# Running the experts' second layer only for gate-kept pairs, in 23 slots, and filling six banks per row in the next layer

**Profile.** How to read it: one execution, slowest core, us unless ns; L and a number is a source line. 1 busy time by engine, 2 the same in 40 slices (tenths; PEclk the granted TensorE clock), 3 DMA queues, 4 the chain that set the end, 5 groups by cost and what they waited for, 6 DMA issues and landing times.

```text
span 1563.3 us, 19651 instructions
## 1 busy us (share of the span) xinstructions
PE 1461.0 (93%) x6703; PEld 1152.6 (74%) x6703; DVE 881.7 (56%) x1456; ACT 497.9 (32%) x849; POOL 389.5 (25%) x526
## 2 busy tenths in 40 slices
PE   6989999999999999999999999859999988999995
PEld 4668787887887887878878778736666657878884
DVE  7676513234234234223354746668999865996654
ACT  7760312122122122213232211125555543332220
POOL 1001000100100001002100202278888852442111
PEclk9999899999999999999999999979999999999998
DMA  2011212114114112126432101167777762100111
GB/s 110 1 68 41 81 55 81 54 47 154 54 47 154 54 47 108 47 108 236 182 121 62 49 12 41 54 203 251 247 249 252 238 188 80 41 27 28 41 41 48
DMA packets 52126, 156.38 MB, mean 100 GB/s; under 512 B 7840, under 2 KB 8352, under 8 KB 49248
## 3 DMA queue, kind: packets, MB, share of 16 engines
q1 hardware_dynamic: 33104, 93.41, 17.4%
q0 software_dynamic: 18960, 62.14, 11.9%
HBM read 124.07 MB, written 31.46 MB: 99 GB/s over the span
## 4 chain that ended last, share of the span: by engine, by line
PE 75%; DVE 7%; POOL 7%; DMA 5%; issue 3%; ACT 2%; SPq 0%; DVEq 0%; ACTq 0%; POOLq 0%
PE banks L1854 15%; PE banks L1856 15%; PE banks L1855 15%; PE banks L1919 12%; PE banks L1842 3%; PE banks L1806 3%; PE banks L1952 3%; DMA gathered<-x_table,src_index 3%; POOL gathered L745 2%; POOL gathered_more L745 2%; DMA gathered_more<-x_table,src_index 2%; DVE banks L1547 2%; POOL edge_attr_split L736 2%; PE banks L1717 1%; PE banks L2046 1%
## 5 line engine op out<-in xcount | busy, mean ns | idle before, releaser
L1854 PE MATMUL banks<-w_first,x_agg_split 128*128 128x512 f32 x400 | 161.3, 403 | 4.5 <-DVE x_agg_split L1467 2.5
L1855 PE MATMUL banks<-w_first,x_agg_split 128*128 128x512 f32 x400 | 157.5, 394 | 0.0
L1856 PE MATMUL banks<-w_first,x_agg_split 128*128 128x512 f32 x400 | 157.3, 393 | 0.0
L701 POOL DMA_DIRECT2D g_spill<-g_out x40 | 21.9, 547 | 495.1 <-DVE r_out L1350 464.4
L1854 PE MATMUL banks<-w_hi,split 128*128 128x512 f32 x320 | 131.8, 412 | 11.0 <-DVE split L1591 5.9
L1854 PE MATMUL banks<-w_second,h_transposed 128*128 128x512 f32 x320 | 125.6, 393 | 6.9 <-DVE h_transposed L1339 6.9
L1856 PE MATMUL banks<-w_hi,split 128*128 128x512 f32 x320 | 127.1, 397 | 0.0
L1855 PE MATMUL banks<-w_lo,split 128*128 128x512 f32 x320 | 127.0, 397 | 0.0
L1855 PE MATMUL banks<-w_second,h_transposed 128*128 128x512 f32 x320 | 125.3, 392 | 0.0
L1856 PE MATMUL banks<-w_second,h_transposed 128*128 128x512 f32 x320 | 125.2, 391 | 0.0
L1345 DVE TENSOR_TENSOR h_nodes<-banks,bias_first 128x512 f32<-128x512 f32 x40 | 27.6, 691 | 145.5 <-PE banks L1856 137.2
(11 more groups left out here) (241 smaller groups left out, 3254.5 us busy)
## 6 DMA issues: line engine op xcount, KB each, us to landing
w_stage<-in_w_dram SPq DMA_DIRECT2D x8, 2048.0 KB, 8.2
g_spill<-g_out POOLq DMA_DIRECT2D x40, 256.0 KB, 2.3
r_spill<-r_out POOLq DMA_DIRECT2D x40, 256.0 KB, 2.6
g_raw<-g_spill SPq DMA_DIRECT2D x8, 1280.0 KB, 8.6
r_ring<-r_spill SPq DMA_DIRECT2D x40, 256.0 KB, 2.7
edge_attr_raw<-in_edge_attr_dram SPq DMA_DIRECT2D x40, 256.0 KB, 2.7
w_raw<-in_w_dram SPq DMA_DIRECT2D x32, 256.0 KB, 3.9
x_for_residual<-x_spill SPq DMA_DIRECT2D x20, 256.0 KB, 2.6
```

The source lines that it names most:

```text
L1854: nc.tensor.matmul(out, xh[:, c], wh[:, k, :], start=start and k == 0, stop=False)
L1855: nc.tensor.matmul(out, xh[:, c], wl[:, k, :], start=False, stop=False)
L1856: last = nc.tensor.matmul(out, xl[:, c], wh[:, k, :], start=False, stop=stop and k == KT - 1)
```

**Starting point.**

| What | Value |
|---|---|
| time, median of 3 runs (lowest, highest) | 1562.07 us (1556.59, 1565.57) |
| profiled execution: its own time, its span | 1564.97 us, 1563.3 us |
| busy: PE, PEld, DVE, ACT, POOL | 1461.0, 1152.6, 881.7, 497.9, 389.5 us |
| granted clock of TensorE, mean | 0.973 |
| chain that ended last, by engine | PE 75%; DVE 7%; POOL 7%; DMA 5%; issue 3%; ACT 2% |
| HBM read, written | 124.07 MB, 31.46 MB |

**Computes.**

```python
def sage_conv(h, W_l, b_l, W_r):
    aggr = segment_sum(h[src], dst) * inv_deg
    return aggr @ W_l + b_l + h @ W_r
gates = softmax(x @ gate_W + gate_b)
top_v, top_i = top_k(gates, 2)               # two of four experts per node
for e in range(4):
    h = x
    for l in range(2):
        h = relu(sage_conv(h, Wl[e, l], bl[e, l], Wr[e, l]))
    expert_outs.append(h)
out = sum over the two chosen experts of h * top_v
# third layer
h = x @ W_self + (segment_sum(x[src], dst) / deg) @ W_neigh + bias   # then two norms
```

**Patch.** Every expert now runs its ten first-layer tiles and then aggregates the hidden rows themselves. Both the hidden rows and their aggregates go to DRAM tables. The gate's choice is turned into ranks by matmuls and integer steps, so that each kept (node, expert) pair has a place in one of 23 slots of 128 rows, a slot holding one expert. Per slot, two indirect DMAs gather the rows, TensorE transposes them and multiplies by the second layer's two matrices, whose position is read into registers; bias and ReLU follow, and the slot is stored. Each node then gathers its two rows back and adds them with the gate's weights. In the third layer, six aggregation tiles are filled together as each input row comes, and the four others afterwards.

```diff
@@ TensorE
+            for e in range(NE):
+                for n in range(NT):
+                    first_layer(e * NT + n)
+                for n in range(NT):
+                    aggregate_hidden(e * NT + n)
...
+            def slot_transpose(s_):
+                pe.wait_ge(slot_gathered_h[s_ % 2], 16 * (s_ // 2 + 1))
...
+                need(pe, hidden_split, s_ - 1)
                 for k in range(KT):
-                    last = nc.tensor.transpose(psum_bank[2][:, P * k:P * (k + 1)], h_nodes[:, k * P:(k + 1) * P], ident[:])
+                    last = nc.tensor.transpose(psum_bank[s_ % 2][:, P * k:P * (k + 1)], slot_gathered[:, 0, k * P:(k + 1) * P], ident[:])
                 last.then_inc(hidden_rows_transposed, 1)
-            def second_layer(m, new=None):
...
+                pe.wait_ge(slot_gathered_agg[s_ % 2], 16 * (s_ // 2 + 1))
+                need(pe, slot_agg_split, s_ - 1)
+                for k in range(KT):
+                    last = nc.tensor.transpose(psum_bank[2 + s_ % 2][:, P * k:P * (k + 1)], slot_gathered[:, 1, k * P:(k + 1) * P], ident[:])
+                last.then_inc(slot_agg_transposed, 1)
+            def slot_product(s_, places):
+                out_ = psum_bank[4 + s_ % 2]
+                need(pe, slot_biased, s_ - 1)
+                for x, mat, ready, first in ((0, 1, hidden_split, True), (1, 0, slot_agg_split, False)):
...
+                    pe.wait_ge(ready, s_ + 1)
+                    for k in range(KT):
+                        c = slice(k * P, (k + 1) * P)
+                        hi, lo = (w_routed[mat][:, bass.ds(places[mat], 1), (half * KT + k) * D:(half * KT + k + 1) * D].rearrange("p a f -> p (a f)") for half in (0, 1))
+                        nc.tensor.matmul(out_, slot_split[:, x, 0, c], hi, start=first and k == 0, stop=False)
+                        nc.tensor.matmul(out_, slot_split[:, x, 0, c], lo, start=False, stop=False)
+                        last = nc.tensor.matmul(out_, slot_split[:, x, 1, c], hi, start=False, stop=not first and k == KT - 1)
+                    last.then_inc(slot_h_used if first else second_linear_done, 1)
+            slot_transpose(0)
+            for s_ in range(SLOTS):
+                places = [pe.value_load(slot_place[0:1, i, s_:s_ + 1], min_val=0, max_val=NE - 1) for i in (0, 1)]
+                if s_ + 1 < SLOTS:
+                    slot_transpose(s_ + 1)
+                slot_product(s_, places)
+            for k in range(NT):
+                pe.wait_ge(features_ready, F_L2 + k + 1)
+                for n in range(EARLY):
+                    for half in (0, 1):
+                        last = nc.tensor.matmul(psum_bank[2 + n], adj_src_dst[:, k, n * P:(n + 1) * P], g2[:, half, k], ...)
...
-            for n in range(NT):
-                if n >= 1:
-                    l2_transpose(n - 1)
...
-                if n >= 1:
-                    l2_linear(n - 1)
+            l2_transpose(0)
+            l2_aggregate(6)
+            l2_aggregate(7)
+            l2_transpose(1)
+            l2_linear(0)
+            l2_aggregate(8)
+            l2_transpose(2)
+            l2_linear(1)
+            l2_aggregate(9)
+            for n in range(3, NT):
+                l2_transpose(n)
+                l2_linear(n - 1)
@@ GpSimd
+            for s_ in range(SLOTS):
...
+                need(g, hidden_rows_transposed, s_)
+                g.indirect_dma_start(slot_gathered[:, 0], None, h_rows[:, :], ...)
...
+                need(g, slot_agg_transposed, s_)
+                g.indirect_dma_start(slot_gathered[:, 1], None, agg_rows[0:upto * NP, :], ...)
+            g.wait_ge(slot_out_stored, 16 * SLOTS)
+            for n in range(3):
+                gather_back(n)
+            for n in range(NT):
+                rstd(n, n % 2, N_L1)
+                if n + 3 < NT:
+                    gather_back(n + 3)
@@ ScalarE, per slot
+                a.wait_ge(hidden_rows_transposed, s_ + 1)
+                need(a, slot_h_used, s_)
+                nc.scalar.activation(slot_split[:, 0, 0], psum_bank[s_ % 2], ACT.Relu).then_inc(hidden_hi, 1)
+                a.wait_ge(slot_agg_transposed, s_ + 1)
+                need(a, second_linear_done, s_)
+                nc.scalar.copy(slot_split[:, 1, 0], psum_bank[2 + s_ % 2]).then_inc(slot_agg_hi, 1)
@@ VectorE, per slot, and per node tile after the slots
+                place = v.value_load(slot_place[0:1, 0, s_:s_ + 1], min_val=0, max_val=NE - 1)
+                v.wait_ge(second_linear_done, s_ + 1)
+                need(v, slot_out_stored, 16 * s_)
+                nc.vector.tensor_tensor(slot_out[:], psum_bank[4 + s_ % 2], bias1_second[:, bass.ds(place, 1)]..., ALU.add).then_inc(slot_biased, 1)
...
+            for n in range(NT):
+                gated(n)
+                x1_stats(n)
+                if n >= 1:
+                    x2_norm(n - 1)
+                if n >= 2:
+                    x2_lo(n - 2)
```

More of the change, by code:

```diff
@@ L49 @@
 AHEAD = 3
+SLOTS = (2 * NP + NE * (P - 1)) // P
+PLACE = ((0, 1, 2, 3), (2, 3, 0, 1))
+EARLY = 6
 EPS = 1e-5
@@ L280, in build @@
[L280 to L284, removed]
+        w_stage2 = at(X_AT, "w_stage2", [P, KT, D])
+        h_split = at(G_AT, "h_split", [P, 2, NT, D], F32R)
+        ROUTE = XSP_AT + 4096
+        earlier = at(ROUTE, "earlier", [P, P])
+        all_ones = at(ROUTE + 512, "all_ones", [P, P])
+        chosen = at(ROUTE + 1024, "chosen", [P, NT, NE])
@@ new lines, in build @@
+        w_routed_raw = [at(ADJ2_AT + i * MAT, f"w_routed_raw_{i}", [P, KT * D]) for i in range(4 * NE)]
+        SLOT_AT = ADJ2_AT + 4 * NE * MAT
+        slot_gathered = at(SLOT_AT, "slot_gathered", [P, 2, D])
+        slot_split = at(SLOT_AT + 4096, "slot_split", [P, 2, 2, D], F32R)
+        slot_out = at(SLOT_AT + 12288, "slot_out", [P, D])
+        bias1_second = at(XSP_AT, "bias1_second", [P, NE, D])
+        assert SLOT_AT + 14336 <= SMALL_AT
+        g2 = at(ADJ2_AT, "g2", [P, 2, NT, D], F32R)
@@ L471, in build @@
         hidden_split = sem("hidden_split")
[L472 to L482, removed]
+        x1_reloaded = [sem(f"x1_reloaded_{i}") for i in range(2)]
+        gated_added = sem("gated_added")
         w2_loaded = sem("w2_loaded")
@@ L551, in _ @@
[L551 to L561, removed]
@@ new lines, in load_routed @@
+            def load_routed(q):
+                e, i = divmod(q, 2)
+                need(sp, routed_weights_loaded[q % 2], 16 * (q // 2))
+                sp.dma_start(w_routed_raw[2 * (NE * i + PLACE[i][e]) + 1][:], w1[e, 1, :, i].rearrange("p k f -> p (k f)")).then_inc(
+                    routed_weights_loaded[q % 2], 16)
+            sp.wait_ge(x1_spilled, 16 * NT // 2)
+            sp.wait_ge(features_ready, F_L1 + NT)
+            sp.wait_ge(node_rows_transposed, T_L1 + NT)
+            load_first(0, 0)
@@ new lines, in _ @@
+            load_first(0, 1)
+            sp.wait_ge(aggregated, A_L1 + NT)
+            sp.dma_start(bias1_first[:], b1[0, 0].partition_broadcast(P)).then_inc(expert_bias_first_loaded, 16)
+            sp.wait_ge(route_constants, 5)
+            sp.dma_start(slot_table.rearrange("(p s) a -> p (s a)", p=P), no_rows[:]).then_inc(slot_table_cleared, 16)
+            for e in range(NE):
+                if e + 1 < NE:
+                    load_first(e + 1, 0)
+                for n in range(NT):
+                    store_h(e * NT + n)
+                if e + 1 < NE:
+                    sp.wait_ge(ex_h_ready, (e + 1) * NT)
+                    sp.dma_start(bias1_first[:], b1[e + 1, 0].partition_broadcast(P)).then_inc(expert_bias_first_loaded, 16)
+                else:
+                    sp.wait_ge(first_linear_done, R_EX + NE * NT)
+                    sp.wait_ge(features_ready, F_EX + NE * NT)
+                    for i in (0, 1):
+                        sp.wait_ge(h_stored[i], 16 * NE * NT // 2)
+                    for q in range(5):
+                        load_routed(q)
+                for n in range(NT):
+                    store_agg(e * NT + n)
+                    if n == 1 and e + 1 < NE:
+                        load_first(e + 1, 1)
+                if e == 2:
+                    sp.wait_ge(slot_table_written, 16 * 2 * NT)
+                    sp.dma_start(slot_rows[:], slot_table.rearrange("(p s) a -> p (s a)", p=P)).then_inc(slot_rows_loaded, 16)
@@ new lines, in _ @@
+            sp.wait_ge(aggregated, A_EX + NE * NT)
+            for q in range(5, 2 * NE):
+                load_routed(q)
+            for i in (0, 1):
+                sp.wait_ge(agg_stored[i], 16 * NE * NT // 2)
+            sp.wait_ge(places_ready, 1)
+            for e in range(NE):
+                sp.dma_start(bias1_second[:, e],
+                             b1[e, 1].partition_broadcast(P)).then_inc(expert_bias_first_loaded, 16)
+            slot_out_rows = slot_outputs.rearrange("(p s) f -> p s f", p=P)
@@ new lines, in _ @@
+            for s_ in range(SLOTS):
+                sp.wait_ge(slot_out_ready, s_ + 1)
```

(234 more changed lines are left out.)

552 lines of the change are left out of this document (279 added, 273 removed).

**Effect.** Run time went down by 3.4%.

The changed kernel takes 1509.11 us (median of 4 runs, 1503.71 to 1511.84), against 1561.41 us for the kernel before: a ratio of 0.966, with a 95% interval of 0.962 to 0.970. It is 52 us faster. The profiled execution took 1509.9 us of span against 1563.3, a difference of 53.4 us.

The account below looks back on a forecast made before the run. The prediction took TensorE to bound the kernel where the change acts. From 1562 us it took off 89 for less TensorE work, added 25 for the slots and 32 for the third layer: 1530 us, range 1493 to 1566.

Parts of the forecast that it names:

- TensorE's work falls by 89 us: Experts' layer 2: 40 tiles become 23 slots, matmuls 218 to 125 us, transposes 24.0 to 28 us, saving 89 us.
- Gathers and register loads lose 25 us, at 7.8 us a slot: Experts' layer 2: single-buffered gathers and two TensorE register loads make a slot 7.8 us against 6.7 of work, losing 25 us.
- The third layer costs 32 us more: Layer 2 of the net no longer overlaps with its input and VectorE becomes the limit: 32 us more than before.
- the two estimates given for it: Net's layer 2 input, run in series: 15 us before the first row and 4.5 us per row.
- VectorE, at 7.2 us a row, becomes the limit of the layer's tail: Net's layer 2: VectorE, 7.2 us of each 10.86 us row, becomes the limit, with no aggregation left to hide it.
- The strongest way to the other side: Expert slots: loads and landings add up, gaps lower the clock, slots take 10.5 us; 1592 us, slower (chance of slower 0.18).

**Why the prediction was right, and where a term was off.**

The forecast was 1530 us, faster, with a range of 1493 to 1566 us; measured were 1509 us. The main cause was named rightly and is shown: layer 2 of the experts runs on 23 tiles instead of 40, and TensorE bounds that stage. With the number of slots alone raised from 23 to 40, the changed kernel took 1616.7 us, 53 us slower than the kernel before, at about 6.3 us for each added slot. So the skipped tiles are more than the whole gain, and the new order by itself costs time.

- *TensorE's work falls by 89 us.* It held. Both expert layers with their aggregation went from 650.7 to 567.1 us, 83.6 us less.
- *Gathers and register loads lose 25 us, at 7.8 us a slot.* This is the term that was mis-sized. After the first, slots took 6.3 us with TensorE busy for 138.1 of 138.4 us, and the loss in the stage was 89 - 84 = about 5 us. With weights picked by constants in place of registers the kernel took 1508.2 us, the same: the loads are free. The gathers, one buffer each, took 0.95 us on GpSimd and landed in 4.0 us in the median, within the slot's time. The prediction added a price for the loads that no row had, and read the landing against the budget without the slack in it. What was lost sits in the first slot, which took 19.9 us for some 8 us of matmuls and transposes: TensorE stood 7.1 us before slot 1's rows, since no product runs ahead of that gather, and after that gap the granted clock was 0.50 (1.2 GHz) up to 663.5 us. Weight loads moved at the same time (DMA share 0.73); whether they slowed the gather was not tried. Against this loss the 6.9 us for which the old second layer's matmuls had waited on VectorE went away, which is why the net is only about 5 us.
- *The third layer costs 32 us more.* The size held, in part by luck: +39.8 us of waiting for the input, -11.0 us from the last row on, together +28.8. Of the two estimates given for it, one was short and one long: after the last slot TensorE stood idle for 20.1 us (15 were estimated), then the other nine rows took 29.3 us, 3.3 us a row (4.5 were estimated). How these and the tail add up to 32 us the prediction does not say.
- *VectorE, at 7.2 us a row, becomes the limit of the layer's tail.* It held. VectorE was busy for 7.2 us of each row; a wait of 0.7 us for GpSimd's step of the norm and the gaps between operations make 8.3. The residual addition left out, 0.72 us of VectorE a row, shortened the row period from 8.30 to 7.65 us and the kernel to 1504.4 us; left out of the kernel before, it changed nothing (ratio 1.001, period 10.87 us).
- *The six banks.* The prediction gave them no term of their own. With the third layer put back in its old order the kernel took 1521.6 us: filling six tiles as the rows come is worth 12.5 us, and without it the change would have given about 40 us.

By the two profiled executions the sum closes: 1530 less 19.6 for the slots, less 3.2 for the third layer, less 1.3 ahead of the experts, plus 2.8 in the edges and the MLP, makes 1508.7 us. The strongest way to the other side, slots of 10.5 us, needed loads and landings to add up in each slot; they did not.

One later theory held only in part. VectorE looked like the limit of all ten rows between the slots and the third layer, busy for 35.0 of 49.4 us. With one of its operations left out of each row (7.3 us in all) the kernel took 1507.9 us, 1.2 us less, and that stage 3.0 us less. The last six rows followed VectorE, at 3.10 us a row instead of 3.67; the rows before them waited for gathers and a reloaded input, and gained nothing.

**What to carry to other kernels.**

Where one engine is busy without a gap, price a change by that engine's work, and add a price for latencies only where they exceed its time per tile, or where no tile runs ahead of them: here gathers of about 5 us, one buffer each, disappeared behind 6.3 us of matmuls, except before slot 1. Look then at the seam behind the stage that became shorter: a stage that needs all of the earlier one's results can't start early, and its neighbours lose the work that hid them. An engine that is busy for most of a stage need not be the limit of all of it: read the timeline row by row before pricing a shorter operation by the number of rows.

**What the runs showed of the hardware.**

Register loads ahead of a tile's matmuls cost nothing that can be measured here: 69 of them fewer changed 1509.1 to 1508.2 us.

In the third layer's tail one VectorE operation, scalar_tensor_tensor on a 128x512 tile, takes 1.77 us instead of 0.75, in eight of ten rows. The timeline of the changed kernel, a first row and a later one:

```profile
880.58 0.75 DVE L1653 SCALAR_TENSOR_TENSOR z<-y,bn_mean_var,bias_gamma_beta 128x512 f32<-128x512 f32 x1 [0.99 <-POOL rstd L743]
...
927.33 1.28 POOL L805 TENSOR_TENSOR table_rows<-x_nodes,b_edge 128x512 f32<-128x512 f32 x1
927.38 1.77 DVE L1653 SCALAR_TENSOR_TENSOR z<-y,bn_mean_var,bias_gamma_beta 128x512 f32<-128x512 f32 x1 [0.70 <-POOL rstd L743]
```

Alone it takes 0.75 us; where a GpSimd addition of two SBUF tiles has started 0.05 us ahead of it, about 1 us is added. The Trainium skill, page "SBUF — State Buffer", section "Who interferes with whom", says that a VectorE instruction with two SBUF inputs contends with a GpSimd instruction that reads SBUF, and that the order of issue decides which of the two blocks. The trace agrees: the addition, which began first, took 1.28 us, as it does alone (1.26 us), and VectorE's operation ended 0.54 us after it, less than its own 0.75 us. The kernel before shows the same (1.78 us in the median of its ten rows). In a tail with VectorE as its limit that is 1 us of each 8.3 us row; no run moved the addition, so the cause is read from the timeline alone.
